# Causal attention: first-pass units of at most 512 columns in four PSUM banks, and another order of scores, values and first pass

## What was changed

First-pass units of the causal attention are split at column 512: a query tile of the second half becomes two units per head, ordered so that the two heads of a pair follow each other with the same columns. `mbank` becomes four buffers of one bank each instead of two of two banks. The maxima of columns 512 and above go to an array of their own, and once a quad one VectorE instruction takes the minimum of the two negated maxima; the transposition of the late half waits for it. In each group the scores of heads 0 and 1 now precede the first-pass units; then come half of those units, the scores of head 2, the values product of the group before, the scores of head 3 and the other units. The constant that sets how far the first pass runs ahead goes from 0.2 to 0.16 of a quad.

```diff
-LATENCY = {False: 0.14, True: 0.2}
+LATENCY = {False: 0.14, True: 0.16}
...
+def unit_columns(unit, causal):
+    return (512 * unit[2], min(512 * (unit[2] + 1), (unit[1] + 1) * P)) if causal else (0, SEQ)
...
-    cost = [0.3 if type(u) is str else 0.2 + ((u[1] + 1) * P if causal else SEQ) / 1000 for u in uses]
+    cost = [0.3 if type(u) is str else 0.2 + np.ptp(unit_columns(u, causal)) / 1000 for u in uses]
...
-    units = [(pr, qt, jj) for h in range(2) for pr in range(2) for qt in range(HTILES * h, HTILES * (h + 1))
-             for jj in range(2)]
+    units = [(pr, qt, k, jj) for h in range(2) for pr in range(2) for qt in range(HTILES * h, HTILES * (h + 1))
+             for k in range(1 + h if causal else 1) for jj in range(2)]
...
+    NM, WIDE = (4, 512) if causal else (2, SEQ)
...
+        negmax2 = sb("negmax2", [P, 2 * BT])
...
-        mbank = ctx.enter_context(nc.psum_tensor(f"{name}_mbank", [P, 2, SEQ], F32))
+        mbank = ctx.enter_context(nc.psum_tensor(f"{name}_mbank", [P, NM, WIDE], F32))
...
-            def transpose_maxima(index, bank, h):
-
-                pe.wait_ge(m_empty, index)
+            def transpose_maxima(n, units_done, quads_done, h):
+
+                pe.wait_ge(m_empty, max(NM + units_done, n + 1))
+                if quads_done and causal:
+                    pe.wait_ge(combined, quads_done)
+                bank = n % NM
...
                     if causal:
+                        issue(scores(q, g, 0, buf), scores(q, g, 1, buf))
                         issue(first_pass(n, middle))
-                        issue(scores(q, g, 0, buf), scores(q, g, 1, buf))
-                        issue(first_pass(middle, end), scores(q, g, 2, buf))
+                        issue(scores(q, g, 2, buf))
+                        previous(q, g)
                         issue(scores(q, g, 3, buf))
-                        previous(q, g)
+                        issue(first_pass(middle, end))
...
-            dve.sem_inc(m_empty, 2)
+            dve.sem_inc(m_empty, NM)
...
-                        nc.vector.tensor_reduce(negmax[:, qt // HTILES, at:at + 1],
-                                                mbank[:, use % 2, 0:(qt + 1) * P if causal else SEQ],
+                        to = negmax2 if k else negmax[:, qt // HTILES, :]
+                        left, right = unit_columns(what, causal)
+                        nc.vector.tensor_reduce(to[:, at:at + 1], mbank[:, (index - 1) % NM, 0:right - left],
                                                 AX.X, ALU.max, negate=True).then_inc(m_empty, 1)
+                if causal:
+                    dve.wait_ge(m_empty, NM + (q + 1) * USES)
+                    nc.vector.tensor_tensor(negmax[:, 1, :], negmax[:, 1, :], negmax2[:], ALU.min
+                                            ).then_inc(combined, 1)
```

More of the change, by code:

```diff
@@ L415, in attention_phase @@
     LATE, TURN = uses.index("late"), uses.index("turn")
-    PAIR_END = [uses.index((pr, BT - 1, 1)) + 1 for pr in range(2)]
+    PAIR_END = [uses.index((pr, BT - 1, 1 if causal else 0, 1)) + 1 for pr in range(2)]
+    NM, WIDE = (4, 512) if causal else (2, SEQ)
     groups = [(h, kt) for h in range(2) for kt in range(4 * h + 4 if causal else BT)]
@@ L425, in attention_phase @@
     COLS = HALF if causal else P
-    assert USES % 2 == 0 and G % 2 == 0 and starts[0] < USES + LATE
+    assert G % 2 == 0 and starts[0] < USES + LATE
     with nc.cleanup_on_exit(), ExitStack() as ctx:
@@ L447, in attention_phase @@
         rows_loaded = [sem(f"rows_loaded{pr}") for pr in range(2)]
-        zeroed, late_loaded, m_full, m_empty, part_ready, e_full, p_full, p_empty, acc_empty = (
-            sem(n) for n in ("zeroed", "late_loaded", "m_full", "m_empty", "part_ready",
+        zeroed, late_loaded, m_full, m_empty, combined, part_ready, e_full, p_full, p_empty, acc_empty = (
+            sem(n) for n in ("zeroed", "late_loaded", "m_full", "m_empty", "combined", "part_ready",
                              "e_full", "p_full", "p_empty", "acc_empty"))
@@ L527, in _ @@
                 if q:
-                    sp.wait_ge(m_empty, q * USES + (LATE + 3))
+                    sp.wait_ge(m_empty, NM + q * USES + (LATE + 1))
                     load_rows(q - 1, 1)
@@ L532, in _ @@
                     load_b(q, q % 2)
-                sp.wait_ge(m_empty, q * USES + (TURN + 3))
+                sp.wait_ge(m_empty, NM + q * USES + (TURN + 1))
                 load_rows(q, 0)
@@ L542, in _ @@
                     load_a(q + 1, pr)
-            sp.wait_ge(m_empty, NQUAD * USES + 3)
+            sp.wait_ge(m_empty, NM + NQUAD * USES + 1)
             load_rows(NQUAD - 1, 1)
@@ L581, in _ @@
         def _(pe):
-            def transpose_maxima(index, bank, h):
-                pe.wait_ge(m_empty, index)
+            def transpose_maxima(n, units_done, quads_done, h):
[3 more added lines that the diff above has]
+                bank = n % NM
                 nc.tensor.transpose(mbank[0:2 * BT, bank, 0:P], negmax[:, h, :], S.ident[:]).then_inc(m_full, 1)
             def a_use(q, use):
-                bank = use % 2
+                bank = (q * USES + use) % NM
                 if uses[use] in ("late", "turn"):
-                    transpose_maxima(q * USES + (use + 1), bank, 1 if uses[use] == "late" else 0)
+                    late = uses[use] == "late"
+                    transpose_maxima(q * USES + use, q * USES + (use - 2), q if late else 0, 1 if late else 0)
                     yield
                     return
-                pr, qt, jj = uses[use]
+                pr, qt, k, jj = uses[use]
                 if (qt, jj) == (0, 0):
@@ L597, in a_use @@
                 pe.wait_ge(m_empty, q * USES + (use + 1))
-                width = (qt + 1) * P if causal else SEQ
+                left, right = unit_columns(uses[use], causal)
                 rows, mine = slice(64 * jj, 64 * jj + AROWS), slice(64 * jj, 64 * (jj + 1))
                 turn = S.anti[mine, 64 * (1 - jj):64 * (2 - jj)]
[L601 to L604, removed]
+                for lo in range(left, right, 512):
+                    hi = min(lo + 512, right)
                     at = [qt * P + COLS * c for c in range(P // COLS)]
@@ L607, in a_use @@
                     for c, (first, end) in enumerate(near):
-                        last = nc.tensor.matmul(mbank[COLS * c:COLS * (c + 1), bank, lo:hi],
+                        last = nc.tensor.matmul(mbank[COLS * c:COLS * (c + 1), bank, lo - left:hi - left],
                                                 S.a_still[rows, pr, at[c]:at[c] + COLS], S.a_moving[rows, pr, lo:hi],
@@ L614, in a_use @@
                             shift = REACH - at[c]
-                            last = nc.tensor.matmul(mbank[COLS * c:COLS * (c + 1), bank, first:end], turn,
+                            last = nc.tensor.matmul(mbank[COLS * c:COLS * (c + 1), bank, first - left:end - left], turn,
                                                     bias_a[mine, pr, first + shift:end + shift], start=False, stop=True)
@@ L701, in first_pass @@
                     elif n == NQUAD * USES:
-                        transpose_maxima(NQUAD * USES + 2, 0, 1)
+                        transpose_maxima(n, n, NQUAD, 1)
                     elif n == NQUAD * USES + 1 and sort:
@@ L772, in quad @@
                     if what == "late":
-                        split(index, q * 2 + 1, q * 64 - 64 if earlier else None, use % 2, 1)
+                        split(index, q * 2 + 1, q * 64 - 64 if earlier else None, (index - 1) % NM, 1)
                     elif what == "turn":
-                        split(index, q * 2 + 2, q * 64 if loaded else None, use % 2, 0)
+                        split(index, q * 2 + 2, q * 64 if loaded else None, (index - 1) % NM, 0)
                     else:
-                        pr, qt, jj = what
+                        pr, qt, k, jj = what
                         dve.wait_ge(m_full, index)
                         at = jj * BT + pr * HTILES + qt % HTILES
-                        nc.vector.tensor_reduce(negmax[:, qt // HTILES, at:at + 1],
-                                                mbank[:, use % 2, 0:(qt + 1) * P if causal else SEQ],
+                        to = negmax2 if k else negmax[:, qt // HTILES, :]
+                        left, right = unit_columns(what, causal)
+                        nc.vector.tensor_reduce(to[:, at:at + 1], mbank[:, (index - 1) % NM, 0:right - left],
                                                 AX.X, ALU.max, negate=True).then_inc(m_empty, 1)
+                if causal:
+                    dve.wait_ge(m_empty, NM + (q + 1) * USES)
+                    nc.vector.tensor_tensor(negmax[:, 1, :], negmax[:, 1, :], negmax2[:], ALU.min
+                                            ).then_inc(combined, 1)
             for q in range(NQUAD):
                 quad(q, q >= 1, q >= 2)
-            split(NQUAD * USES + 1, NQUAD * 2 + 1, NQUAD * 64 - 64, 0, 1)
```

(1 more changed line is left out.)

## The program it belongs to

```python
q, k, v = jnp.split(x @ W_attn + b_attn, 3, axis=-1)      # each to (B, H, T, D)
rel_bias = _t5_rel_bias(bias_table, T)
att = jnp.einsum('bhtd,bhsd->bhts', q, k) * (1.0 / math.sqrt(D))
att = att + rel_bias
att = jnp.where(causal, att, -jnp.inf)
att = jax.nn.softmax(att, axis=-1)
y = jnp.einsum('bhts,bhsd->bhtd', att, v)
```

## Where the time went without the edit

| what | before |
|---|---|
| time, median of 3 | 1140.49 us (1136.69 to 1141.01) |
| the profiled execution: its time, its span | 1136.72 us, 1134.9 us |
| PE, DVE, ACT busy over the whole span | 933.7, 821.1, 621.7 us |
| first and last bias matmul of the scores (second attention) | 574.9 and 847.7 us |
| first matmul of the first pass (second attention) | 545.0 us |
| TensorE clock granted, 540 to 580 us and 580 to 620 us | 0.50 and 0.99 of full speed |

### Profiler output for the unedited kernel

The page is one execution under the profiler, slowest core; times in us unless marked ns, Lnnn a source line. Parts: engine busy times, 40 slices in busy tenths (PEclk is TensorE's granted clock), DMA queues, the critical chain, the costliest instruction groups (busy, mean ns, idle before and its releaser), DMA issues. The chain is left out here.

```text
span 1134.9 us, 22212 instructions
## 1 busy us (share of the span) xinstructions
PE 933.7 (82%) x8663; PEld 482.4 (43%) x8663; DVE 821.1 (72%) x1538; ACT 621.7 (55%) x1318; POOL 137.1 (12%) x146
## 2 busy tenths in 40 slices
PE   5289999999899968945699999999888996676598
PEld 4112222222222217933245444454437775644468
DVE  6597999999899804555676777666726668899587
ACT  4307888888788873425046666665661335333362
POOL 3006300000000144720000000000000001111122
PEclk9658999999999998977579999999998997889699
DMA  4645513304403043826703233332100000000001
GB/s 139 181 82 124 132 39 96 95 3 97 96 1 97 31 102 117 257 75 222 155 22 86 51 72 77 78 86 64 29 1 2 5 1 1 1 1 1 3 6 33
DMA packets 60537, 78.26 MB, mean 69 GB/s; under 512 B 18696, under 2 KB 44065, under 8 KB 60386
## 3 DMA queue, kind: packets, MB, share of 16 engines
q1 hardware_dynamic: 52482, 52.87, 18.8%
q0 software_dynamic: 6896, 23.07, 6.9%
q10 hardware_dynamic: 1056, 0.91, 0.3%
HBM read 51.37 MB, written 17.90 MB: 61 GB/s over the span
## 5 line engine op out<-in xcount | busy, mean ns | idle before, releaser
L780 DVE TENSOR_REDUCE a_negmax<-a_mbank 128x1 f32<-128x1024 f32 (+7 forms) x512 | 485.9, 987 | 110.9 <-PE a_mbank L615 76.7
L746 ACT ACTIVATE a_probs<-a_ebank 128x512 f32<-128x512 f32 (+3 forms) x896 | 432.9, 554 | 216.1 <-PE a_ebank L645 106.2
L608 PE MATMUL a_mbank<-a_moving,a_still 48*128 48x512 bf16 (+4 forms) x1280 | 274.7, 382 | 55.0 <-DVE a_negmax L780 21.3
L636 PE MATMUL a_ebank<-b_moving,b_still 50*128 50x512 bf16 (+4 forms) x1280 | 269.5, 360 | 28.9 <-ACT a_probs L746 25.0
L659 PE MATMUL a_acc<-a_probs,a_slot_v 128*32 128x512 f32 (+3 forms) x1792 | 221.1, 566 | 0.7 <-ACT a_probs L746 0.7
L636 PEld LDWEIGHTS a_ebank<-b_moving,b_still 58*64 58x64 bf16 (+1 forms) x1280 | 84.1, 101 | 220.3 <-ACT a_probs L746 175.6
L608 PEld LDWEIGHTS a_mbank<-a_moving,a_still 56*64 56x64 bf16 (+1 forms) x1280 | 69.1, 104 | 176.1 <-DVE a_negmax L780 110.2
L645 PE MATMUL a_ebank<-a_bias_b,anti 64*64 64x176 bf16 (+4 forms) x1728 | 96.7, 228 | 0.0
L645 PEld LDWEIGHTS a_ebank<-a_bias_b,anti 64*64 64x64 bf16 x1728 | 68.2, 108 | 7.5 <-issue 0.5
L615 PE MATMUL a_mbank<-a_bias_a,anti 64*64 64x176 bf16 (+3 forms) x576 | 65.2, 242 | 0.0
L1599 POOL TENSOR_TENSOR f_xb<-x,b_row 128x512 f32<-128x512 f32 x4 | 4.9, 1258 | 438.1 <-SPq L1293 438.1
(11 more groups left out here) (359 smaller groups left out, 1131.8 us busy)
## 6 DMA issues: line engine op xcount, KB each, us to landing
a_slot_v<-vo SPq DMA_DIRECT2D x16, 512.0 KB, 5.3
stack<-s_parts SPq DMA_DIRECT2D x16, 384.0 KB
b_moving<-stack SPq DMA_DIRECT2D x64, 96.0 KB, 3.5
b_still<-stack SPq DMA_DIRECT2D x32, 192.0 KB, 4.2
a_still<-stack SPq DMA_DIRECT2D x62, 96.0 KB, 2.6
a_moving<-stack SPq DMA_DIRECT2D x62, 96.0 KB, 2.6
stack<-s_parts SPq DMA_DIRECT2D x16, 256.0 KB
a_bias_b<-trow SPq DMA_DIRECT2D x32, 66.0 KB, 4.2
```

The lines of the kernel that those rows point to most:

```text
L608: last = nc.tensor.matmul(mbank[COLS * c:COLS * (c + 1), bank, lo:hi], S.a_still[rows, pr, at[c]:at[c] + COLS], S.a_moving[rows, pr, lo:hi ...
L636: last = nc.tensor.matmul(ebank[COLS * c:COLS * (c + 1), s % NE, lo:512], S.b_still[rows, buf, pr, at:at + COLS], S.b_moving[rows, buf, h, ...
L746: nc.scalar.activation(probs[:, g % 2, j, lows[g]:512], ebank[:, s % NE, lows[g]:512], ACT.Exp).then_inc(p_full, 1)
L780: nc.vector.tensor_reduce(negmax[:, qt // HTILES, at:at + 1], mbank[:, use % 2, 0:(qt + 1) * P if causal else SEQ], AX.X, ALU.max, negate= ...
```

## Measured

Change in run time: -3.1%.

The changed kernel takes 1103.49 us (median of 4, 1096.91 to 1111.31) against 1138.99 us for the kernel before in the same series (median of 4); the ratio is 0.969, with a 95% interval of 0.965 to 0.974. The profiled execution took 1107.07 us, with a span of 1105.3 us. Each ratio in this text compares only executions in the faster of a kernel's two states, so it can differ a little from the quotient of the medians.

What follows compares the result with a forecast made beforehand. TensorE was taken to set the second attention's pace, busy 36.8 of a steady 40 us. About 3 us less in each of eight quads, 25 us off, gave 1115 us, range 1098 to 1134.

Steps and rivals of the forecast that it cites:

- the sum of eight quads at 3 us each: Second attention: about 3 us saved in each of its eight quads of 34.1 us, 25 us off in all.
- a floor of 20 us: Second attention, 580 to 845 us: least cost of the bank waits, from TensorE's idle 10.9 and 9.5 us; ceiling 84 us.
- The change attacks both waits: Weight loads' waits in the second attention, 48.5 us for first-pass banks and 35.2 us for score banks, would both be attacked.
- ping-pong: Second attention: the engines waited for wait themselves, ScalarE 71.4 us for score biases, VectorE 67.2 us for the first pass.
- The score waits "should nearly go": Score banks: with three tiles queued for ScalarE, the 35.2 us of weight-load waits nearly vanish, in the last quad too.
- The lost overlap of head 2's scores with the first pass: Twelve groups a quad lose about 0.4 us each, 4.8 us a quad, ending at 1152 us; slower by over 0.5%: 0.09.
- Neighbouring units of two heads overlap on the array: First pass: two heads' 512-column units of one tile stand next to each other and can overlap; no size given.
- 2.4 us more VectorE work a quad: First-pass maxima: two halves cost 0.15 us more, sixteen times a quad; VectorE goes from 24.2 to 26.6 us a quad.

## Afterwards

### Why the prediction was right in direction and range, and where it was wrong

The main cause, as the runs show it: the gain of 35.5 us (1138.99 to 1103.49) needs two parts of the change together, four first-pass buffers in place of two and the first-pass units behind the scores of heads 0 and 1, which is half a group later. Short units in four banks with the old order took 1138.8 us, nothing gained; the new order with the old two buffers took 1155.1 us, 1.3% lost; the new order with two one-bank buffers took 1184.0 us. With everything changed but the first pass in its old places, half a group earlier, the kernel took 1140.8 us. The granted clock differed between these runs, but quads at the full clock say the same: 34.4 us before, 33.7 with short units in four banks alone, 36.0 with the order alone, 33.8 with the first pass half a group earlier, 30.7 with the whole change.

- **Outcome.** Forecast were 1115 us (1098 to 1134), measured 1103.5: the side and the range held, at 35 us gained instead of 25.
- **The step that missed a term: the sum of eight quads at 3 us each.** Its size came out well, in part by luck: the stretch with both passes fell by 23.6 us and the scores alone by 2.5, together 26.1 for a forecast 25. But the forecast had taken its 25 from near a floor of 20 us, TensorE's own idle time for banks, and over these two stretches TensorE's idle time fell by 9.4 us only (24.85 to 15.42). The other 16.7 us are busy time (250.4 to 233.7): as many matmuls, closer together by the records. So most of the gain there came out of time that the forecast had counted as work. What the sum left out is the first pass alone ahead of the first score, 29.9 us before and 20.8 after. There TensorE had worked at half clock (granted 0.50) in turns with VectorE; with four banks VectorE is busy 20.15 of 20.8 us. With two one-bank buffers and all else as changed that stretch took 29.5 us: the number of buffers is the cause.
- **"The change attacks both waits", as two contributions that add up: wrong.** The waits were read rightly as a ping-pong, but each part alone only moved them. With short units in four banks alone TensorE's idle time for first-pass banks fell to 1.3 us, while 9.9 us appeared before the transpositions of the maxima and the weight loads still waited 43.9 us for first-pass banks. With the order alone the idle time for first-pass banks rose from 10.9 to 26.8 us; why was not isolated.
- **The score waits "should nearly go": half right.** TensorE's own idle time for ScalarE fell from 9.5 to 4.0 us, and ScalarE is busy 28.3 of 40 us instead of 24.7. The weight loads wait longer for it than before (64.4 us, not 35.2), by the records under running matmuls.
- **The lost overlap of head 2's scores with the first pass, priced at up to 4.8 us a quad and made the strongest way to a slower kernel: wrong.** With that mixing put back into the changed kernel it took 1103.2 us, and a quad 31.0 us instead of 30.7: having the overlap saves nothing there, so losing it has no price.
- **Neighbouring units of two heads overlap on the array: no gain.** With the units of one head kept together the kernel took 1103.2 us as well, and a quad 31.1 us instead of 30.7.
- **2.4 us more VectorE work a quad: mis-sized.** The durations were right (682 ns for 512 columns), but reductions queued behind one another overlap by 0.08 us each: laid end to end the trace's records of this attention grew from 193.2 to 210.7 us, the time they cover only from 185.4 to 187.4, about 0.3 us a quad. VectorE's whole busy time in a quad went from 24.2 to some 24.6 us, where 26.6 was forecast.

Still open is why half a group decides so much, and why the matmuls close up. Shown is where the time goes when the first pass stands ahead of the scores. The last stretch takes 12.7 us longer, some 10 of them, as an estimate, by a lower clock: the kernel before took 33.5 us there at the full clock and this one 43.7. At the transposition of the late maxima the stalls are longer (TensorE 1.20 us against 0.71 in one quad, ScalarE behind it 1.35 against 0.58); the group with that transposition loses 1.0 of the 3.0 us a quad, and the rest has no cause shown. An untested rival for what is called the order here is the lead: half a group earlier is about the 0.04 of a quad by which the change lowers the constant that sets how far the first pass runs ahead, and no run changed that constant alone. The old order with the constant already lowered, and four banks, took 1138.8 us; a still smaller constant there might bring part of the gain, and the old constant in the new order with four banks might lose it. Not tried either was whether, with the scores first, the values must stand ahead of head 3.

### What to carry to other kernels

On an engine that works in program order, buffer depth and order of issue are one decision: a unit that waits for its buffer holds up everything behind it, so try them together before discarding either, and with them how far the producer runs ahead: here half a group earlier cost the whole gain. Compare stretches of equal granted clock before calling a part worthless, as some of the orders here came with a lower clock. Don't take the engine's idle time for the measure of what its waits cost: here more was won in busy time than in idle time. Look for the stretch with the same ping-pong at half clock ahead of the steady loop: it gave a quarter of the gain here. A cost per instruction from isolated records is an upper bound when the instructions queue.

### What the runs showed of the hardware that was not expected

TensorE's granted clock differed between kernels that issue the same scores in the last stretch, scores alone. In the profiled executions the kernel before and the changed one had the full clock there (granted 1.00, 2.4 GHz; 33.5 and 31.0 us). Those with short units in the old order and with the first pass in its old places had 0.64 and 0.65, so by these averages 1.2 GHz for most of the stretch, and it took 43.0 and 43.7 us. In the last of these TensorE had idled 1.5 us at the transposition of the last maxima as the stretch began, in the changed kernel 0.8. By the 33.5 us of the kernel before, an estimate, about 10 of the 37 us by which the last of these is slower than the changed kernel are this. It is not the profiled execution alone: in all ten of that kernel the mean granted clock of the whole run was 0.880 to 0.896, in the 19 of the kernel before in the same series 0.889 to 0.909. Neither order nor buffers foretell the clock by themselves: the new order with the old two buffers had 0.71 in that stretch, and with two one-bank buffers 0.85.

The Trainium skill describes such a case ("TensorE: Matmul & The Clock Gate", "A second HAM failure mode: psum-queue depth-cycling"): short pauses between groups of matmuls that cycle through banks let the clock swing between half and full rate. With short units in the old order the trace agrees in kind: four quads in a row had 0.91 to 0.95 granted, the two behind them 1.00. Which pause starts such a fall was not isolated, and the kernel before, with the same order in the last stretch, kept the full clock there in its profile.
